# Splitting normalised rows in tile order, and embedding eight tiles in one run, in a vision transformer on one core

### What is the reference?

```python
h = einsum('bnd,de->bne', patches(x), W) + b          # 1024 rows x 768 -> 192
h = concatenate([broadcast(cls_tok), h], axis=1)      # 64 x 17 tokens
y = layernorm(h) @ fq_weight(w_qkv).T + b_qkv         # 1088 x 192 -> 576
y, _ = fq_act(y)                                      # scale from the min and max of all of y
```

### Which lines change?

The parts of the normalised rows lie in tile order, 1024 columns, and the class token, which is the same for all images, is one further column in place of 64. The copy of y out of PSUM puts the columns into token order; VectorE computes the class column of y from its product and writes it to all 64 places. Transposes and splits of the first four tiles stand between the embeddings of the later ones, and the transposes of the weights ahead of the last embedding. The bias of the embedding is a product with a row of ones. ScalarE copies all six blocks of a patch tile and the embedded tile; VectorE packs two more of the tiles of images. Normalised rows, residues and parts lie in the memory of W2, whose load now waits for the extremes of y.

```diff
-        xn = part(area_d, 0, [NT, C])
-        residue = [part(area_d, NT * C + 512 * i, [512]) for i in range(2)]
...
-        x_part = part(area_c, 0, [3, 2, T], BF16)
+        early = w2_sb[:, :, :, :].rearrange("p e f c -> p (e f c)")
+        XW = 2 * IMAGES + 2
+        xn = part(early, 0, [NT, C])
+        o = NT * C
+        residue = [part(early, o, [2])] + [part(early, o + 2 + IMAGES * i, [IMAGES]) for i in range(4)]
+        o += 2 + 4 * IMAGES
+        x_part = part(early, o, [3, 2, XW], BF16)
+        o += 3 * XW
+        assert o <= E * F * C // 128
...
-        XG = [(range(0, 4), 0), (range(0, 4), 1), (range(8, 9), None), (range(4, 8), 0), (range(4, 8), 1)]
-        XG_BANK = (6, 7, 0, 7, 6)
-        XG_A = 3
-
-        PIECES = [(0, 512), (1024, T), (512, 1024)]
-
-        def y_bank(c, s):
-            a, b = PIECES[s]
-            return (c, 0) if s != 1 else (6, c * (b - a))
-
-        LN1_TILES = [0, 1, 2, 3, 8, 4, 5, 6, 7]
-        LN1_COLS = [(0, 5), (5, 9)]
+        XG = [(8, None), (0, 0), (0, 1), (4, 0), (4, 1)]
+        XG_BANK = (7, 6, 7, 7, 6)
+
+        CLS = 2 * IMAGES
+        PIECES = [(0, IMAGES), (IMAGES, CLS), (CLS, CLS + 1)]
+        CLS_BANK = 6
+
+        def y_half(t, c):
+            return y_sb[0:HALF, c, t * T // 2:(t + 1) * T // 2]
+
+        LN1_COLS = [(NT - 1, NT), (0, 4), (4, 8)]
...
+        def token_part(q, i):
+            t, half = XG[i]
+            if half is None:
+                return x_part[0:HALF, q, :, CLS]
+            return x_part[0:HALF, q, half, t * 128:t * 128 + IMAGES]
+
+        def turned_rows(i):
+            return ps[0:HALF, XG_BANK[i], 0:2 if XG[i][1] is None else IMAGES]
+
+        def as_parts(ap, i):
+            return ap[0:HALF]
 
...
+            sp.wait_ge(stat_ready, 1)
             for c in range(FC):
                 sp.dma_start(w2_sb[:, :, c, :], w2[:, c * 128:(c + 1) * 128, :].rearrange("e p d -> p e d")).then_inc(w2_in, 16)
...
             def embed(j):
-                pe.wait_ge(xt_ready_v, j + 1)
-                pe.wait_ge(xt_ready_a, j + 1)
+                pe.wait_ge(xt_ready, j + 1)
                 if j == 0:
                     pe.wait_ge(tokw_in, 16)
+                    pe.wait_ge(tokb_in, 16)
                 if j >= 2:
                     pe.wait_ge(embed_done, j - 1)
                 for k in range(KC):
-                    mm = pe.matmul(ps[:, 4 + j % 2, 0:C], x_t[j % 2][:, k, :], tokw_sb[:, k, :],
-                                   start=k == 0, stop=k == KC - 1)
-                mm.then_inc(embed_psum, 1)
+                    pe.matmul(ps[:, 4 + j % 2, 0:C], x_t[j % 2][:, k, :], tokw_sb[:, k, :], start=k == 0, stop=False)
+                pe.matmul(ps[:, 4 + j % 2, 0:C], ones_f[0:1, :], tokb_row[0:1, :], start=False,
+                          stop=True).then_inc(embed_psum, 1)
...
             embed(0)
             turn_patches(2)
             embed(1)
+            turn_vectors()
             turn_patches(3)
             embed(2)
             turn_patches(4)
             embed(3)
             turn_patches(5)
+            turn_normalised(0)
             embed(4)
             turn_patches(6)
             embed(5)
+            turn_normalised(1)
+            turn_normalised(2)
             turn_patches(7)
             embed(6)
             turn_weights(0)
             turn_weights(1)
-            turn_vectors()
-            turn_normalised(0)
-            turn_normalised(1)
-            turn_normalised(2)
             embed(7)
 
             def y_of(s, c):
                 a, b = PIECES[s]
-                bank, col = y_bank(c, s)
+                bank, col = (c, 0) if s < 2 else (CLS_BANK, c)
                 if s == 0 and c >= 4:
                     pe.wait_ge(embed_done, c + 3)
-                if s == 2:
+                if s == 1:
                     pe.wait_ge(y_ready, c + 1)
-                for n, (k, q) in enumerate([(k, q) for q in range(3) for k in range(2)]):
+                for n, (q, k) in enumerate([(q, k) for q in range(3) for k in range(2)]):
                     mm = pe.matmul(ps[0:HALF, bank, col:col + b - a], w_t[:, k, c * HALF:(c + 1) * HALF],
                                    x_part[0:HALF, q, k, a:b], start=n == 0, stop=n == 5)
-                mm.then_inc(y_psum, 1)
-
-
-            pe.wait_ge(lo_done, XG_A)
+                return mm
+
+            pe.wait_ge(w_t_ready, 2)
+            pe.wait_ge(lo_done, 1)
+            for c in range(6):
+                mm = y_of(2, c)
+            mm.then_inc(y_psum, 1)
+            pe.wait_ge(lo_done, 3)
             for c in range(3):
-                y_of(0, c)
+                y_of(0, c).then_inc(y_psum, 1)
             turn_normalised(3)
             turn_normalised(4)
             for c in range(3, 6):
-                y_of(0, c)
+                y_of(0, c).then_inc(y_psum, 1)
             pe.wait_ge(lo_done, 5)
-            for s in (1, 2):
-                for c in range(6):
-                    y_of(s, c)
+            for c in range(6):
+                y_of(1, c).then_inc(y_psum, 1)
 
 
...
-            def patches_out(j):
-                v.wait_ge(xt_psum, j + 1)
-                if j >= 2:
-                    v.wait_ge(embed_psum, j - 1)
-                v.tensor_copy(x_t[j % 2][:, X_SPLIT:KC, :].rearrange("p k t -> p (k t)"),
-                              ps[:, 2 * (j % 2) + 1, 0:(KC - X_SPLIT) * 128]).then_inc(xt_ready_v, 1)
-
-            def embedded(j):
-
-                v.wait_ge(embed_psum, j + 1)
-                v.tensor_tensor(pay[:, j, 0:C], ps[:, 4 + j % 2, 0:C], tokb_row[:, :], ALU.add).then_inc(embed_done, 1)
+            def statistics(j):
                 v.wait_ge(embed_done, j + 1)
-                mark(v.bn_stats(bn[:, LN1_TILES.index(j), :], pay[:, j, 0:C]))
+                mark(v.bn_stats(bn[:, j, :], pay[:, j, 0:C]))
...
+            def residue_of(i):
+                v.wait_ge(hi_done, i + 1)
+                v.tensor_tensor(as_parts(residue[i], i), turned_rows(i), token_part(0, i), ALU.subtract).then_inc(res_done, 1)
+
+            def lowest(i):
+                v.wait_ge(mid_done, i + 1)
+                v.tensor_tensor(token_part(2, i), as_parts(residue[i], i), token_part(1, i), ALU.subtract).then_inc(lo_done, 1)
+
...
+            pack(0)
+            pack(2)
+            v.wait_ge(w_in, 32)
+            mark(v.tensor_reduce(w_max[h96], wr, AX.X, ALU.max))
+            v.wait_ge(small_in, 16 * 3)
+            then(v.bn_stats(bn[:, NT - 1, :], pay[:, NT - 1, 0:C]))
+            part_variance(0)
+            statistics(0)
+            then(v.tensor_reduce(w_min[h96], wr, AX.X, ALU.min))
+            pack(4)
+            statistics(1)
+            vectors_out()
+            weight_scales()
+            statistics(2)
+            pack(6)
+            part_rows(0)
+            statistics(3)
             v.wait_ge(vec, marked())
             part_variance(1)
+            residue_of(0)
+            statistics(4)
+            part_rows(1)
+            lowest(0)
+            weight_integers(range(8))
+            statistics(5)
+            residue_of(1)
+            residue_of(2)
+            statistics(6)
+            lowest(1)
+            lowest(2)
+            weights_out(0)
+            weights_out(1)
+            statistics(7)
+            v.wait_ge(vec, marked())
+            part_variance(2)
+
+            def extremes_of(p, i, values, n=1):
+
+                mark(v.tensor_reduce(stat[p, 0, 1 + i:1 + i + n], values, AX.X, ALU.max))
+                mark(v.tensor_reduce(stat[p, 1, 1 + i:1 + i + n], values, AX.X, ALU.min, negate=True))
+
+            def y_extremes(t, c):
+                v.wait_ge(y_ready, 6 * t + c + 1)
+                extremes_of(h96, 6 * t + c, y_half(t, c))
+
+            v.wait_ge(y_psum, 1)
+            then(v.tensor_tensor(cls_y[h96], ps[h96, CLS_BANK, 0:6], w_scale[h96, 0:6], ALU.mult))
+            then(v.tensor_tensor(cls_y[h96], cls_y[h96], bq_col[h96, 0:6], ALU.add))
+            v.tensor_copy(y_sb[h96].rearrange("p c (b n) -> p c b n", n=N)[:, :, :, 0],
+                          cls_y[h96].unsqueeze(2).to_broadcast([HALF, 6, B])).then_inc(cls_ready, 1)
+            v.wait_ge(cls_ready, 1)
             y_extremes(0, 0)
-            part_rows(1)
+            part_rows(2)
             y_extremes(0, 1)
             residue_of(3)
             residue_of(4)
+            y_extremes(0, 2)
             lowest(3)
             lowest(4)
-
-            for c in range(2, 6):
+            for c in range(3, 6):
                 y_extremes(0, c)
-            v.wait_ge(y_ready, 12)
-            extremes_of(h96, 6, y_sb[h96, :, PIECES[1][0]:PIECES[1][1]], 6)
             for c in range(6):
-                y_extremes(2, c)
+                y_extremes(1, c)
 
...
-                act.copy(x_t[j % 2][:, 0:X_SPLIT, :].rearrange("p k t -> p (k t)"),
-                         ps[:, 2 * (j % 2), 0:X_SPLIT * 128]).then_inc(xt_ready_a, 1)
```

(173 more changed lines are left out.)

32 lines of the change are left out of this document (7 added, 25 removed).

### Where does the old version spend its time?

How to read it: one execution, slowest core, us unless ns; L and a number is a source line. 1 busy time by engine, 2 the same in 40 slices (tenths; PEclk the granted TensorE clock), 3 DMA queues, 4 the chain that set the end, 5 groups by cost and what they waited for, 6 DMA issues and landing times.

```text
span 246.3 us, 4419 instructions
## 1 busy us (share of the span) xinstructions
PE 180.6 (73%) x1551; PEld 138.2 (56%) x1551; DVE 175.0 (71%) x447; ACT 141.6 (58%) x199; POOL 36.8 (15%) x60
## 2 busy tenths in 40 slices
PE   3699962978997974438795423099779999999970
PEld 3599851545587874437694113096245666655650
DVE  0378847759959998997958799983645777766641
ACT  2448364296569599999710733204666776677610
POOL 8401011100000000000000000337310211112211
PEclk9999995597985555558955555569999999999997
DMA  7969998930000000000000894002340010000000
GB/s 245 310 212 321 314 213 252 298 104 0 0 3 0 4 0 0 0 3 0 3 0 3 225 430 181 0 16 85 80 126 7 17 33 15 3 16 21 16 24 0
DMA packets 16006, 22.04 MB, mean 90 GB/s; under 512 B 1167, under 2 KB 15184, under 8 KB 15600
## 3 DMA queue, kind: packets, MB, share of 16 engines
q1 hardware_dynamic: 13616, 19.31, 25.5%
q0 software_dynamic: 992, 1.69, 2.1%
q10 hardware_dynamic: 1376, 0.75, 1.2%
HBM read 18.86 MB, written 3.24 MB: 90 GB/s over the span
## 4 chain that ended last, share of the span: by engine, by line
PE 47%; ACT 23%; DVE 19%; DMA 4%; issue 4%; ACTq 1%; POOL 1%; DVEq 0%; POOLq 0%
PE ps L775 9%; PE ps L570 8%; PE ps L753 6%; PE ps L517 6%; ACT area_d L1481 4%; DMA area_d<-in_L_tok_W_dram 4%; PE ps L763 4%; ACT area_a L1468 4%; PE ps L748 4%; PE ps L653 3%; ACT area_c L1401 2%; DVE area_c L329 2%; DVE small L941 2%; DVE small L942 2%; ACT area_c L1405 2%
## 5 line engine op out<-in xcount | busy, mean ns | idle before, releaser
L1288 DVE TENSOR_TENSOR area_a<-ps,area_d 64x384 f32<-64x384 f32 x48 | 26.7, 555 | 10.0 <-PE ps L755 8.8
L570 PE MATMUL ps<-area_c,w_t 96*96 96x512 bf16 (+1 forms) x108 | 22.6, 376 | 8.3 <-DVE area_c L935 8.3
L775 PE MATMUL ps<-w_sb,area_a 128*64 x144 | 25.5, 327 | 2.0 <-issue 1.1
L777 PE MATMUL ps<-area_c,area_a 128*64 128x192 f32 x144 | 25.5, 327 | 0.0
L775 PEld LDWEIGHTS ps<-w_sb,area_a 128*64 128x64 f32 x144 | 19.6, 137 | 8.2 <-issue 6.1
L570 PEld LDWEIGHTS ps<-area_c,w_t 96*96 96x96 bf16 x108 | 12.0, 140 | 18.3 <-DVE area_c L935 9.0
L636 PE MATMUL ps<-identb,area_a 96*102 96x96 bf16 x128 | 11.1, 257 | 12.9 <-ACT area_d L1481 10.6
L1572 ACT ACTIVATE area_a<-ps 128x768 f32<-128x768 f32 x12 | 9.7, 810 | 18.1 <-PE ps L763 18.1
L458 POOL DMA_INDIRECT out_dram<-area_a x12 | 11.7, 972 | 56.2 <-DVE area_a L1303 56.2
L777 PEld LDWEIGHTS ps<-area_c,area_a 128*64 128x64 f32 x144 | 19.6, 137 | 0.0
L517 PE MATMUL ps<-area_d,area_a 128*128 128x192 f32 x96 | 17.1, 328 | 1.8 <-DMA area_d<-in_L_tok_W_dram 1.8
(11 more groups left out here) (238 smaller groups left out, 436.6 us busy)
## 6 DMA issues: line engine op xcount, KB each, us to landing
w_sb<-in_L_ffn_W_dram SPq DMA_DIRECT2D x6, 768.0 KB, 10.9
area_a<-in_x_dram SPq DMA_DIRECT2D x2, 1536.0 KB, 10.3
w_sb<-in_L_ffn_W_dram SPq DMA_DIRECT2D x2, 1536.0 KB, 13.1
area_d<-in_L_ffn_b_dram SPq DMA_DIRECT2D x1, 3072.0 KB, 14.7
w_rest<-in_L_ffn_W_dram SPq DMA_DIRECT2D x2, 768.0 KB, 17.2
slots<-area_c SPq DMA_DIRECT2D x1, 1176.0 KB, 7.1
area_a<-slots SPq DMA_DIRECT2D x1, 784.0 KB, 4.9
area_c<-in_L_ffn_b_dram SPq DMA_DIRECT2D x1, 768.0 KB, 8.0
```

The costliest lines, as they stand in the source:

```text
L570: mm = pe.matmul(ps[0:HALF, bank, col:col + b - a], w_t[:, k, c * HALF:(c + 1) * HALF], x_part[0:HALF, q, k, a:b], start=n == 0, stop=n == 5)
L775: pe.matmul(ps[unit(0), Y_BANK, 0:C], h_t[k][:, f, unit(0)], w2_sb[:, even, f, :], start=f == 0, stop=f == FC - 1)
L777: mm = pe.matmul(ps[unit(1), Y_BANK, 0:C], h_t[k][:, f, unit(1)], w2_odd[k][:, f, :], start=f == 0, stop=f == FC - 1)
L1288: v.tensor_tensor(g_sb[k][unit(u), a * FH:(a + 1) * FH], ps[unit(u), 2 * k + a, 0:FH], b1_rows[unit(u), e[u], a * FH:(a + 1) * FH], ALU.ad ...
```

### How long did it take before?

| | before |
|---|---|
| time, median of three | 249.5 us |
| time of the profiled execution | 248.03 us |
| its span | 246.3 us |
| busy: TensorE, VectorE, ScalarE | 180.6, 175.0, 141.6 us |
| granted clock, 30 to 40 us | 0.90 |
| granted clock, 40 to 50 us | 0.59 |
| granted clock, 50 to 60, 60 to 70 us | 0.93, 0.90 |

### What happened to the run time?

New time over old: 0.9722, so faster.

The changed kernel takes 241.26 us (median of four runs, 239.19 to 242.15), the kernel before in the same comparison 248.66 us (246.15 to 249.65). The ratio is 0.9722, with a 95% interval of 0.9671 to 0.9773. The ratios, here and in the experiments, are of runs in the faster of a kernel's two states, so that they are not the quotients of the medians exactly. The span of the profiled execution goes from 246.3 to 240.3 us.

The account below looks back on a forecast made before the run. One chain through four engines bounds the kernel up to the first quantised product; extremes ending at 61.4 us against 69.7 gain 8.3 us, fewer router copies about 1 us more, giving 240.2 us, range 236 to 245.

Parts of the forecast that it names:

- The passes would cost 0.7 us in place of 1.3, and the copies of y 1.3 in place of 0.78: Split of the normalised rows: contiguous passes 0.7 us, not 1.3; each of twelve reordering copies of y 1.3 us, not 0.78.
- The extremes would take 19.4 us from their start: VectorE from about 42 us: 24 reductions at 0.64 us, 1.2 us of rows, four split passes at 0.7 us; ending 61.4.
- TensorE embeds the tiles, ending at 29.5 us: Start of the chain before: TensorE embeds until 29.5 us, then idles while ScalarE and VectorE split the normalised rows.
- The bias product would cost 0.33 us for each tile, 2.6 us in all: Embedding on TensorE: bias adds two records to twelve, 2 x 1.97/12 = 0.33 us for each tile, 2.6 us in all.
- The change gains by taking the first split behind the embedding, so that it runs beside it: First split taken behind the embedding, with contiguous passes; first extremes expected at about 42 us in place of 45.56.
- The class token would cost about 2 us of TensorE: TensorE work ahead of the first extremes: the class token costs about 2 us.
- About 1 us from fewer copies of the router ahead of the first use of the scale: After the extremes: about 1 us more gain because fewer router copies stand ahead of the bounds, beside the 8.3 us.
- Behind that moment all follows alike: After the extremes: all that follows waits for their end; W2, loaded later, is wanted far behind that.
- The way to a slower kernel that the prediction named: Embedding: ScalarE's in-order queue holds each of eight tiles up 1.5 us more, products at lower clock: 253 us; slower 0.04.

### Why was the prediction right, and where it was off?

The prediction was 240.2 us in a range of 236 to 245, and the kernel took 241.26. The main cause of the gain is the contiguous split: with the parts put back into token order, everything else kept, the first use of the scale of y moved from 64.56 to 69.53 us, so 4.97 of the 7.70 us that the change gains there went again, and the ratio to before rose from 0.9722 to 0.9851 (the two intervals touch). In a pair of kernels with the first split put behind the weights, the same step moved that moment from 64.99 to 68.61 us; a second execution of the changed kernel had it at 64.70 us, within 0.14 us of the first. So the contiguous split is worth 3.6 to 5.0 us of the 7.70. The main reason why the gain is not larger is the bias product: with the bias added by VectorE again, which also drops ScalarE's copy of the embedded tile, the scale came into use 3.29 us earlier and the kernel took 236.26 us, 0.9446 of before.

The forecast was a gain of 9.3 us from 249.5; the runs beside each other gave 7.4, from 248.66. That it came so near owes something to luck, because the sum has errors on both sides: the bias product cost more than its term and the class token's split, which the sum leaves out, gave something back.

- *The passes would cost 0.7 us in place of 1.3, and the copies of y 1.3 in place of 0.78.* Right: a pass took 0.53 to 0.68 us and a copy 1.28 (the kernel before: 1.3 or so, and 0.78). Twelve scattered passes on a chain between two engines became twelve scattered copies, which ScalarE makes while VectorE, at 1.25 us for two extremes, is busy anyway. The Trainium skill, SBUF — State Buffer, in its note on cachelines under "Door 1: The DMA port swizzle", lets bf16 elements step by up to eight for free. The trace disagrees: with a step of four ScalarE's pair of passes took 2.50 us in place of 1.07. The Trainium skill, Vector Engine (DVE) Microarchitecture Reference, section 5.2, says that a port keeps its full rate only where elements come in runs of at least two adjacent 4-byte words. VectorE's pair at 2.44 us in place of 1.27 points the same way, though its elements are bf16.
- *The extremes would take 19.4 us from their start.* Right: 19.33 us, where they took 24.10 before. They end at 63.09 us and not at 61.4 because they start at 43.76 us and not at 42. With the parts back in token order they took 21.94 us, so 2.61 of the 4.77 us are the passes. Read from the traces, the class token's 36 products (1.8 us), which stood inside this phase before and now stand ahead of it, are most of the rest.
- *TensorE embeds the tiles, ending at 29.5 us.* That is the end of the seventh tile. The eighth stood at 33.76 us before, under the split, where TensorE would have waited anyway:

```profile
33.76 2.22 PE L517 MATMUL ps<-area_d,area_a 128*128 128x192 f32 x12
```

After, it is the last of the run, its products and its bias from 36.25 to 38.79 us in the chain, and the sum has no term for it.
- *The bias product would cost 0.33 us for each tile, 2.6 us in all.* This is the term that failed, by size. A tile's period went from 2.61 us before, here with its six products and the next tile's transposes, to 3.27 us:

```profile
14.53 1.95 PE ps L517 x12
16.48 0.66 PE ps L505 x6
```

That is 0.66 us for each tile, twice the estimate, and 5.3 us for eight. The product itself takes 0.52 us of the chain, and the transposes behind it 0.81 in place of 0.66. Without it the products for y began only 2.90 us earlier (35.82 in place of 38.72), because VectorE then ends the chain in that stretch. I had taken its price from products that follow others of their kind. TensorE's weight loads after (start, length, instruction, idle before) show what the change of kind adds:

```profile
34.81 0.29 PEld L537 LDWEIGHTS ps<-tokb_row,ones_f 1*128 1x128 f32 x2 [0.23 <-issue]
35.33 0.75 PEld L502 LDWEIGHTS ps<-identb,area_d 96*96 96x96 bf16 x15 [0.23 <-issue]
```

Each of these changes, into the bias product and out of it, has 0.23 us in which the load waits for nothing that the profile shows. A single row is hardly cheaper to load than 128, as the views of the two lines show (min, median and max ns):

```profile
L537 PEld LDWEIGHTS ps<-tokb_row,ones_f x16: 181/182/184, 13.5 to 38.3; 1*128 1x128 f32 x16
```

```profile
L536 PEld LDWEIGHTS ps<-area_d,area_a x96: 186/190/192, 11.3 to 37.8; 128*128 128x128 f32 x96
```

The Trainium skill, TensorE: Matmul & The Clock Gate, section "LDWEIGHTS (loading the stationary operand)", says that the load goes by the columns and not by the rows; 182 and 190 ns for the same 128 columns agree.
- *The change gains by taking the first split behind the embedding, so that it runs beside it.* Off in its reason: with the split put back behind the weights, in the contiguous layout, the first use of the scale came only 0.43 us later and the ratio was 0.9686. With contiguous passes the split is so short that its place hardly matters.
- *The class token would cost about 2 us of TensorE.* Right in size: its 36 products take 1.8 us. One column in place of 64 saves nothing of it: with 64 columns again they took 1.8 us as well, and the scale came into use at 64.57 us in place of 64.56. What the class token's move gives is that its split no longer ends the first split (some 2.2 us of the chain before), which the prediction left out; that is read from the traces and was not run by itself.
- *About 1 us from fewer copies of the router ahead of the first use of the scale.* Right at that moment: 1.16 us lost before, 0.04 after. But two copies only moved behind it, and ScalarE is busy 1.2 us longer in the stretch that follows; how much of the gain is left at the end is not shown.
- *Behind that moment all follows alike.* The prediction carried the gain to the end unchanged; 1.78 of the 7.70 us were gone by the end of the product of the probabilities with the values, at a granted clock of 0.54 in place of 0.81 in 5 us of it. A second execution of the same kernel had 0.79 there and lost about 1 us less; 0.76 us stayed lost. So the clock of this stage differs between executions. What decides when it falls was not settled, and neither was the cause of the 0.76 us, for which the two moved copies and the load of W2, which now falls in that stretch, are candidates.

The way to a slower kernel that the prediction named, ScalarE as a queue that holds up each tile, did not come: TensorE ends every piece of the chain in the embedding. That ScalarE takes all patches, that the weights are turned earlier and that W2 is loaded later were not undone by themselves, so their shares stay open.

### What carries over to other kernels?

When a tensor must change its order, put the strided access where an engine off the critical path does it once, and not in a chain of short passes that hand a tile back and forth between engines. A product added to TensorE to spare another engine is paid by the period that it adds, switches of kind included, while the spared engine may take the work for less: measure both engines' idle time in that stretch first. Judge an early stage by the moment at which the next one can start, because the clock further down can add or hide a microsecond or more in either direction; but see whether work was only moved past that moment.

### What did the runs show of the hardware?

- 36 bf16 products of 64 columns cost no more than 36 of one column: 1.8 us with either width. With the 18 products of 512 columns that follow it was 5.71 us with either, at a granted clock of 1.00. In the first execution of the changed kernel it was 7.39 us: the clock was 0.50 over 42 to 44 us, and the 18 took 5.8 us in place of 4.1.
- The same ScalarE passes over 96x512 values took 2.50 us a pair where they wrote bf16 with a step of four elements, and 1.07 and 1.22 us where they wrote without a gap.
- A one-row f32 product between others took 0.52 us of the chain, where the two records of one of the 128-row products take 1.95/6 = 0.33 us, and lengthened the transposes behind it by 0.15 us.
- The granted clock of the same 5 us, relative to the first use of the scale of y within 0.14 us, was 0.54 in one execution and 0.79 in another of the same kernel. With the parts in token order it stayed at 1.00 there, and the stage from the first use of the scale to the end of the product was 4.29 us shorter than in the first execution after.
